# Value products by four units, a value projection ahead of the third transposes, gates ranked on 64 partitions, token sums on VectorE, stores on SP

## The edit

Five things. The token sums of the gates are taken by VectorE from the banks of the transposed rows, and no longer by 16 TensorE products; the sigmoid's exponential is taken earlier. The ranks of the 32 gates of both batch entries are taken on 64 partitions (two small products bring the rows out and back) and no longer by 32x32 comparisons on two partitions; the eight projections are spread in another order between these steps, all ahead of the mixing. In units of layer 0 with odd number, half of the next value projection moves ahead of the third transposes. In layer 1 the value products run for four units together, every fourth s, with six slots of probabilities (one of them in x's own rows, once those are stored) in place of four. SP starts the stores of q and k rows to the scratch and of x to the output; GpSimd did both.

```diff
-        def dve_part(dve, x_ready):
+        def dve_part(dve, x_ready, sums, sums_done):
...
+            for n in range(2 * DC):
+                c, b = n // 2, n % 2
+                dve.tensor_reduce(sums[:, c, b:b + 1], banks[n][:, :], AX, ALU.add).then_inc(sums_done, 1)
...
-                row = g[:, 8:9, :].to_broadcast([B, E0, E0])
-                col = g[:, 8, :].rearrange("b (e o) -> b e o", o=1).to_broadcast([B, E0, E0])
-                link(dve.tensor_tensor(cmp1[:, :, :], row, col, ALU.is_gt))
-                link(dve.tensor_tensor(cmp2[:, :, :], row, col, ALU.is_equal))
-                dve.wait_ge(loaded_sel, 80)
-                link(dve.tensor_tensor(cmp2[:, :, :], cmp2[:, :, :], below[:, :, :], ALU.mult))
-                link(dve.tensor_tensor(cmp1[:, :, :], cmp1[:, :, :], cmp2[:, :, :], ALU.add))
-                link(dve.tensor_reduce(g[:, 11, :], cmp1[:, :, :], AX, ALU.add))
+                low(0)
+                each = banks[4][0:B * E0, 0:E0]
+                dve.wait_ge(spread_out, 1)
+                dve.wait_ge(loaded_sel, 96)
+                dve.tensor_tensor(ranks[:, 0, :], each, own_col, ALU.mult).then_inc(rank_step, 1)
+                dve.wait_ge(rank_step, 1)
+                dve.tensor_reduce(rank[:, 0:1], ranks[:, 0, :], AX, ALU.add).then_inc(rank_step, 1)
...
+                dve.tensor_scalar(ranks[:, 3, :], own_col, rank[:, 1:2], None, ALU.mult).then_inc(rank_step, 1)
+                low(1)
...
-                for c in range(DC):
-                    for b in range(B):
-                        for j in range(TS):
-                            mm = pe.matmul(banks[4][:, c * B + b:c * B + b + 1],
-                                           xn[:, b * TS + j, c * P:(c + 1) * P], ones[:, 0:1],
-                                           start=(j == 0), stop=(j == TS - 1))
-                mm.then_inc(rep_done, 1)
                 pe.wait_ge(lo_done, 2 * DC)
                 project(0)
...
-                for n in range(1, len(FIRST_BANKS)):
+                project(1)
+                pe.wait_ge(gate_step, 8)
+                pe.wait_ge(loaded_sel, 96)
+                pe.matmul(banks[4][0:B * E0, 0:E0], gate_sel[:, :], g[:, 8, :], start=True, stop=True).then_inc(spread_out, 1)
+                project(2)
+                pe.wait_ge(rank_step, 6)
+                pe.matmul(banks[4][0:B, 2 * E0:3 * E0], back_sel, ranks[:, 3, :], start=True, stop=True).then_inc(ranked, 1)
+                for n in (3, 4):
                     project(n)
-                pe.wait_ge(gate_step, 22)
+                pe.wait_ge(gate_step, 17)
                 pe.transpose(banks[4][0:E0, 0:B], g[:, 15, :], ident[0:B, 0:B]).then_inc(r_turned, 1)
+                project(5)
                 pe.wait_ge(r_sp_done, 3)
...
+                for n in range(len(FIRST_BANKS), 2 * UNITS):
+                    project(n)
...
-                for n in range(len(FIRST_BANKS), 2 * UNITS):
-                    project(n)
...
                     if project:
                         project_qk(u, i + 1, r + QK_USE[u], u % 2)
+                    if u % 2 and project:
+                        project_v(u // 2, i + 1, r + V_USE[u // 2], (0,))
                     att.turn(pe, U, u, 2)
...
                     if u % 2 and project:
-                        project_v(u // 2, i + 1, r + V_USE[u // 2])
+                        project_v(u // 2, i + 1, r + V_USE[u // 2], (1,))
...
-                def weigh_v(duo, part):
-                    us = (2 * duo, 2 * duo + 1)
-                    b = duo % B
-                    for kt in ([0], [1, 2, 3])[part]:
+                def weigh_v(quad, part):
+                    us = range(QUAD * quad, QUAD * (quad + 1))
+                    for kt in (2 * part, 2 * part + 1):
...
                 for s in range(UNITS1):
-                    if s >= 3:
-                        weigh_v((s - 3) // 2, (s - 3) % 2)
+                    weighs = s > QUAD and s % QUAD == 1
+                    if weighs:
+                        weigh_v(s // QUAD - 1, 0)
                     if s + 2 < UNITS1:
                         scores(s + 2)
+                    if weighs:
+                        weigh_v(s // QUAD - 1, 1)
...
-                        if n == 0 and u >= SLOTS:
-                            act.wait_ge(pv_done, 2 * ((u - SLOTS) // 2) + 2)
+                        if n == 0 and u >= PSLOTS:
+                            act.wait_ge(pv_done, 2 * ((u - PSLOTS) // QUAD + 1))
+                        elif n == 0 and u == PSLOTS - 2:
+                            act.wait_ge(rows_blanked, 32)
+                        elif n == 0 and u == PSLOTS - 1:
+                            act.wait_ge(out_stored, 64)
...
             def second_sp(sp):
+                for n in range(4):
+                    sp.wait_ge(biased1, 2 * n + 2)
+                    sp.dma_start(out[2 * n * P:(2 * n + 2) * P, :].rearrange("(t p) d -> p t d", p=P),
+                                 xs[:, 2 * n:2 * n + 2, :]).then_inc(out_stored, 16)
...
-                pool.wait_ge(biased1, NT)
-                for n in range(4):
-                    pool.dma_start(out[2 * n * P:(2 * n + 2) * P, :].rearrange("(t p) d -> p t d", p=P),
-                                   xs[:, 2 * n:2 * n + 2, :]).then_inc(out_stored, 16)
...
+            for head in range(2):
+                sp.wait_ge(pool_rows[head], 16 * 4)
+            for m in range(DC):
+                for k in range(2):
+                    sp.wait_ge(ring1_free, low_count(1, m, k))
+                    for which in range(2):
+                        sp.dma_start(scratch[k, which, m * P:(m + 1) * P, :], qk1[which][:, k, m, :].bitcast(F32))\
+                          .then_inc(stored_rows[m], 16)
             second_sp(sp)
```

More of the change, by code:

```diff
@@ L480, in build @@
     tile_e = place("tile_expert", [P, TILES], I32)
-    o_rows = [None, place("pv_rows1", [P, PAIRS1 // 2, S])]
+    o_kept = [None, place("pv_rows1", [P, PAIRS1 // 2 - 1, S]), None]
+    probs_T.append(place("probs1_T4", [P, SCORES]))
     l1_end = at_offset[0]
-    assert l1_end <= nc.sbuf_top - 4 * E1 * IC * D - 1056, l1_end
+    assert l1_end <= nc.sbuf_top - 4 * E1 * IC * D, l1_end
+    probs_T.append(xs[:, :, :].rearrange("p t d -> p (t d)")[:, 0:SCORES])
+    PSLOTS = len(probs_T)
     at_offset[0] = small_end
     w1_all = place("w_gate_up", [P, E1, DC, 2 * INNER])
-    o_rows[0] = place("pv_rows0", [P, PAIRS1 // 2, S])
+    o_kept[0] = place("pv_rows0", [P, PAIRS1 // 2, S])
     at_offset[0] = tok_at
@@ L598, in build @@
         gs = sbuf(st1, "gating_scalars", [B, 8])
-        cmp1, cmp2 = (xn[0:B, k * TS:(k + 1) * TS, :].rearrange("b t d -> b (t d)")
-                      .rearrange("b (e j) -> b e j", e=E0) for k in range(2))
-        below = att.probs[0][0:B, 0:E0 * E0].rearrange("b (e j) -> b e j", e=E0)
+        token_sums = sbuf(st1, "token_sums", [P, DC, B])
+        gate_sel = sbuf(st1, "gate_sel", [B, B * E0])
+        gate_rows = sbuf(st1, "gate_rows", [B * E0, 2 * E0 + B])
+        below, own_col, back_sel = gate_rows[:, 0:E0], gate_rows[:, E0:2 * E0], gate_rows[:, 2 * E0:]
+        ranks = sbuf(st1, "gate_ranks", [B * E0, 4, E0])
+        rank = sbuf(st1, "gate_rank", [B * E0, 2])
         spread = raw[:, :, :].rearrange("p c n -> p (c n)").rearrange("p (t n) -> p t n", t=EH)
@@ L615, in build @@
         bias_scaled = sem("bias_scaled")
-        rep_done = sem("rep_done")
+        sums_done = sem("sums_done")
+        spread_out = sem("gates_by_row")
+        rank_step = sem("rank_step")
+        ranked = sem("ranked")
         gate_step = sem("gate_step")
@@ L650, in _ @@
                 sp.dma_start(gates[:, :], ins["gates"]).then_inc(loaded_sim, 16)
-                for tile, name in ((below, "below"), (sel_half[:, :], "sel_half"), (sel_tile[:, :], "sel_tile"),
+                for tile, name in ((gate_sel[:, :], "gate_sel"), (gate_rows[:, :], "gate_rows"), (sel_half[:, :], "sel_half"), (sel_tile[:, :], "sel_tile"),
                                    (same_h[:, :], "same_h"), (mask[:, :], "after")):
@@ L675, in _ @@
                 pool.memset(mask_row[:, 0:S - P], 0.0).then_inc(consts_done, 1)
-                pool.wait_ge(loaded_sel, 80)
+                pool.wait_ge(loaded_sel, 96)
                 pool.tensor_scalar(mask_row[:, S - P:S], mask[:, :], MASKED, 1.0, ALU.mult, ALU.mult)\
@@ L700, in _ @@
                 ln_act(act)
+                act.wait_ge(loaded_sim, 32)
+                act.activation(g[:, 3, :], gates[:, :], ACT.Exp, scale=-1.0).then_inc(gate_act, 1)
                 act.wait_ge(bias_scaled, 1)
                 high(0)
-                act.wait_ge(gate_step, 2)
+                act.wait_ge(gate_step, 4)
                 act.activation(g[:, 2, :], g[:, 1, :], ACT.Sqrt).then_inc(gate_act, 1)
                 act.activation(gs[:, 1:2], gs[:, 0:1], ACT.Sqrt).then_inc(gate_act, 1)
-                act.wait_ge(loaded_sim, 32)
```

(99 more changed lines are left out.)

21 lines of the change are left out of this document (3 added, 18 removed).

## What the kernel has to compute

```python
# layer 0, feed-forward: per batch entry, gates mix 32 experts' weights
seq_rep = mean(hidden, axis=1)
logits = normed(seq_rep) @ normed(sim_matrix) - sigmoid(gates)
gated = relu(logits); mask = gated > 0; inactive = sum(mask, axis=1) == 0
_, fb_idx = top_k(logits, 16)                  # used where a row is inactive
routing = softmax(where(mask > 0, gated, -max))
combined = einsum('be,bteh->bth', routing, v_all * mask)
# layer 0: 16 heads of 128; layer 1: 16 heads of 16, with ALiBi; both causal
p = softmax(where(causal, q @ k.T * scale + alibi, -max)); out = (p @ v) @ Wo + bo
# layer 1, feed-forward: each token goes to 2 of 8 experts
y = (silu(gate) * up) @ down_proj.T
```

## The kernel as it stood

| what | us |
|---|---|
| median of three timed runs | 736.62 |
| time of the profiled execution | 733.3 |
| its span | 731.4 |
| PE busy | 673.8 (92%) |
| DVE busy | 405.5 (55%) |
| ACT busy | 321.5 (44%) |
| POOL busy | 245.0 (33%) |
| L1146 PE, products of probs_T and v, x256 | 44.1 |
| L1362 DVE, maxima of layer 1, x128 | 59.1 |
| L1285 ACT, exponentials of layer 1, x96 | 43.6 |

### Profiler output for the unedited kernel

The page is one execution under the profiler, slowest core; times in us unless marked ns, Lnnn a source line. Parts: engine busy times, 40 slices in busy tenths (PEclk is TensorE's granted clock), DMA queues, the critical chain, the costliest instruction groups (busy, mean ns, idle before and its releaser), DMA issues.

```text
span 731.4 us, 12685 instructions
## 1 busy us (share of the span) xinstructions
PE 673.8 (92%) x3946; PEld 531.0 (73%) x3946; DVE 405.5 (55%) x1173; ACT 321.5 (44%) x726; POOL 245.0 (33%) x355
## 2 busy tenths in 40 slices
PE   4788899999999999999999799998999999999992
PEld 4577788888888889888898687665666567666661
DVE  5544566666666666666666776777665253222221
ACT  2303555555455564555554634465556321222220
POOL 5600525234262351614415439304400022223331
PEclk9979999999999999999999998599999999999997
DMA  9301861001010020100000007867762022443322
GB/s 294 101 0 53 248 255 43 16 1 57 0 43 14 0 57 0 43 14 0 14 0 8 1 19 162 300 174 232 227 176 77 8 37 32 70 58 55 54 30 22
DMA packets 32025, 54.85 MB, mean 75 GB/s; under 512 B 6062, under 2 KB 21838, under 8 KB 30448
## 3 DMA queue, kind: packets, MB, share of 16 engines
q1 hardware_dynamic: 23616, 33.72, 15.9%
q0 software_dynamic: 7216, 12.23, 8.3%
q10 hardware_dynamic: 1152, 8.39, 3.5%
HBM read 37.50 MB, written 14.72 MB: 71 GB/s over the span
## 4 chain that ended last, share of the span: by engine, by line
PE 70%; DVE 7%; issue 4%; ACT 4%; DMA 2%; SPq 2%; POOL 0%; DVEq 0%; ACTq 0%; POOLq 0%
PE bank L34 12%; PE bank L36 11%; PE bank L1203 11%; PE bank L35 11%; PE bank L1223 5%; PE bank L1146 5%; PE bank L240 3%; PE bank L1096 3%; PE bank L1130 3%; ACT probs L257 2%; PE bank L1114 2%; DVE probs_T_lo L284 2%; DVE bank L272 1%; PE bank L1214 1%; ACT qk_T_hi L428 1%
## 5 line engine op out<-in xcount | busy, mean ns | idle before, releaser
L294 POOL TENSOR_SCALAR probs<-probs,recip 128x512 f32<-128x512 f32 (+3 forms) x128 | 66.2, 536 | 196.6 <-DVE recip L278 196.6
L1203 PE MATMUL bank<-w_gate_up,tile_T 128*128 x184 | 86.9, 594 | 0.0
L1067 POOL DMA_INDIRECT out_x<-expert_out,expert_out_id x23 | 35.9, 1562 | 146.0 <-DVE expert_out L1525 103.8
L257 ACT ACTIVATE probs<-bank,neg_max 128x512 f32<-128x512 f32 (+3 forms) x128 | 66.4, 525 | 40.4 <-DVE neg_max L272 36.9
L272 DVE CUSTOM_DVE_ANT_0 bank<-bank,mask_row 128x512 f32<-128x512 f32 (+3 forms) x128 | 60.6, 516 | 32.7 <-PE bank L36 31.2
L1362 DVE CUSTOM_DVE_ANT_0 bank<-bank,mask_row 128x512 f32<-128x512 f32 (+3 forms) x128 | 59.1, 523 | 31.4 <-PE bank L1096 31.2
L431 DVE SCALAR_TENSOR_TENSOR qk_T_lo<-bank,biases,qk_T_hi 128x512 fp32r<-128x512 f32 x64 | 47.4, 748 | 36.8 <-ACT qk_T_hi L428 36.8
L240 PE MATMUL bank<-ident,probs 128*128 128x128 f32 x320 | 46.4, 276 | 17.4 <-DVE probs_T_lo L284 15.1
L264 ACT ACTIVATE probs_T_hi<-bank 128x512 fp32r<-128x512 f32 (+1 forms) x96 | 47.1, 530 | 31.0 <-PE bank L240 31.0
L428 ACT ACTIVATE qk_T_hi<-bank,biases 128x512 fp32r<-128x512 f32 x64 | 44.2, 690 | 35.9 <-PE bank L36 35.2
L284 DVE TENSOR_TENSOR probs_T_lo<-bank,probs_T_hi 128x512 fp32r<-128x512 f32 (+1 forms) x96 | 54.2, 592 | 6.8 <-ACT probs_T_hi L264 6.8
(11 more groups left out here) (290 smaller groups left out, 1684.9 us busy)
## 6 DMA issues: line engine op xcount, KB each, us to landing
w_gate_up<-in_w_gate_up ACTq DMA_DIRECT2D x8, 1024.0 KB, 5.7
qk_raw<-in_w_qk SPq DMA_DIRECT2D x16, 256.0 KB, 2.6
w_down<-in_w_down SPq DMA_DIRECT2D x4, 1024.0 KB, 14.3
q_rows<-head_rows SPq DMA_DIRECT2D x48, 64.0 KB
k_rows<-head_rows SPq DMA_DIRECT2D x48, 64.0 KB
moe_rows<-blank SPq DMA_DIRECT2D x1, 2967.0 KB, 13.5
tile_rows<-moe_rows SPq DMA_DIRECT2D x23, 129.0 KB, 2.1
v_raw<-in_w_v SPq DMA_DIRECT2D x8, 256.0 KB, 2.8
```

The costliest lines, as they stand in the source:

```text
L257: act.activation(self.probs[u % 2][:, P_AT[q]:P_AT[q] + (q + 1) * P], SCORE_BANK[q], ACT.Exp, bias=self.neg_max[:, u % 2, q:q + 1], scale= ...
L294: pool.tensor_scalar(row, row, self.recip[:, u % 2, q:q + 1], 1.0, ALU.mult, ALU.mult)\
L1203: mm = pe.matmul(GU_BANKS[k % 2][h][:, :], x_T[k % 2][:, c, :], w1_all[:, bass.ds(e, 1), c, h * INNER:(h + 1) * INNER] .rearrange("p o n - ...
```

## Expected

TensorE, busy for 92% of the span, was taken to bound the kernel. From 736.6 us, 7 for the gates, 7 for layer 0's attention and 10 for layer 1's were subtracted, giving about 713 us, between 702 and 727.

## Measured

Faster: a run takes 3.3% less time than it did.

| what | before | changed |
|---|---|---|
| median, us | 735.83 (4 runs, 733.46 to 736.78) | 709.89 (4 runs, 706.45 to 716.17) |
| ratio to before | 1 | 0.9673, 95% interval 0.9628 to 0.9717 |
| profiled execution, span, us | 733.3, 731.4 | 710.06, 708.1 |
| PE busy, us | 673.8 | 658.9 |

The account below looks back on a forecast made before the run.

Parts of the forecast that it names:

- 7 us for the gates: Gates: dropping TensorE's token sums and moving projections forward saves 7 us of 14.5 us of sums and idle time.
- 7 for layer 0's units: Layer 0's attention: half a value projection fills the third transposes' 8.5 us of waits for the first bank, saving 7 us.
- 10 for layer 1's attention: Layer 1's attention: value products of four units overlap, saving 10 us of a possible 19 us over 16 pairs.
- I leave its length alone: Gates' chain: comparisons go, but two TensorE trips and three evictions come in, so no change of length was booked.
- the chain starts about 4 us earlier: Gates: without the token sums on TensorE, the chain starts about 4 us earlier, after VectorE's own reductions.
- I take 10 of the 19 us: Layer 1's attention: 10 us booked, as VectorE's loop holds three units in four and head loads have less time.
- Slower by late head rows and a low clock: Layer 1: late stores and head loads idle TensorE, twelve more units at the lower clock, 741 us; chance of slower 0.06.
- The stores: Stores on SP ahead of the first head loads: may cost a microsecond or two, within layer 1's booked 10 us.

## Review

### Why the prediction came out right in the total, and where it was wrong inside it

The prediction was 713 us, in the range of 702 to 727; measured were 709.89. Its sum had three terms, 7 us for the gates, 7 for layer 0's units and 10 for layer 1's attention. Between the profiled executions the three stages became 8.6, 10.3 and 3.3 us shorter, and the expert tiles 1.1. So the total held because the first two terms were too small by about as much as the third was too large, and that it came so close is in part luck.

- **The main cause of the gain is that TensorE no longer stands idle in the gates and in layer 0.** With the new gates and the value projection ahead of the third transposes alone, and layer 1 untouched, the kernel took 712.13 us beside 736.95 before, a ratio of 0.9659 (0.9589 to 0.9730); the whole change has 0.9673 (0.9628 to 0.9717).
- **Layer 0: right in the mechanism, the term mis-sized.** The prediction said that half a value projection fills the wait ahead of the third transposes, and took 7 of the 8.5 us that the middle iterations show. The stage became 10.3 us shorter. In the middle iterations the waits fell from 8.5 to 1.0 us, and over the whole stage, whose first and last iterations have the wait too, from 15.1 to 6.0. With the projection put back whole behind the value products, the stage was 12.0 us longer than in the changed kernel and the time 725.05 us.
- **The gates: 7 us said, 8.6 measured; the step "I leave its length alone" failed.** It speaks of the chain of small VectorE steps, from the norms of the token sums to the transposed gates, that TensorE waits for. That the chain starts about 4 us earlier held: 4.5 us, once the profiles are taken in which the normalisations of rows ahead of it ended alike (norms at 21.55 us with the new gates, at 26.04 with the old ones). But the chain also became some 3 us shorter (11.2 us from the norms to the transposed gates, for 14.3 and 14.4): five steps of 1.21 us over 1,024 elements on two partitions became six of about 0.2 us over 32 elements on 64 partitions. With the two trips through TensorE, the part from the last step of the logits to the mask of the inactive rows takes 3.2 us, where it took 7.3. Only 2.3 us of the stage came back when the token sums alone were put back on TensorE (one run): the projections behind them then took 0.39 us a product from 27 us on, and not from 30.5 on. Why they do is not shown, as the granted clock reads 1.00 throughout. And a gain that the prediction did not have is the clock behind the chain: the mixing took 9.84 us at a granted clock of 0.73 after the idle time, and now takes 7.31 at 1.00.
- **Layer 1: the step that failed is "I take 10 of the 19 us".** The prediction let the value products of four units overlap, which saves TensorE 19 us, and gave up 9 of them, to the loop of VectorE and ScalarE and to later head rows (the rows of queries and keys that come back by DMA into four slots). The products do overlap, as was said: those of four units take 2.43 us, where those of two took 2.41. In the steady part the loop holds nothing: with the loads of head rows left out, four units take 11.25 us, 2.81 each, about the 2.8 that was worked out for TensorE alone. It is the late head rows that the term had too small. With their loads left out the stage took 112.2 us with products by four and 123.6 by two, a gain of 11.4; with them it was 122.8 to 126.1 us in four profiled kernels by four, and 126.1 and 123.6 in two by two. No gain is left that can be told from this spread.
- **How the gain goes.** A slot is loaded again only when its last head is done, and a faster loop leaves the transfer less time: four units lie between a slot's last use and its next, and they took 13.58 us by two and take 11.25 by four. In the one wait that was followed through the queue, the rows were there 11.9 us after their slot had come free, 2.42 us too late. In the changed kernel TensorE's products waited 5.2 us in all for head rows, against 0.9 in the kernel with the new gates and the value projection alone. The clock then fell to its lower level. Over the windows of 6 us from 486 to 540 us, the shortfall of the granted clock from 1.00 sums to 8.5 us in the changed kernel, and to none in the other. Together the two are enough for the 10.6 us by which the stage is shorter without the loads (112.2 for 122.8). The shorter products could have saved 18.6 us (8 times the 2.33 us by which four units are shorter without loads); of this 7 us do not come even without the loads. The first five units and what leads to the sixth take 33.5 us by four and 33.6 by two, much of it at the lower clock; the units from there to the last take 73.7 us for 86.4; and from there to the first expert product it is 5.0 us, at the lower clock, for 3.5 at the full one. Before that last fall TensorE waits 1.1 us for ScalarE. Whether more slots or earlier loads would bring the gain back was not run.
- **Slower by late head rows and a low clock** was the way that the prediction named for the other side, at 741 us. It is what happened in layer 1, but it took back that stage's gain and no more. Late stores had no part in it that can be shown.
- **The stores.** Started by SP ahead of the first head loads, they were said to cost a microsecond or two. With them back on GpSimd the kernel took 713.44 us, whose interval (0.9634 to 0.9722) is that of the change: no difference can be shown.

### What to carry to other kernels

A wait that comes back in every iteration is worth its length times its count over the whole stage, and work that needs nothing from it fills it almost free: look for such work first. Before a term is booked for less TensorE work, ask how long a slot's refill takes and how much time the faster loop leaves it; here four slots nearly sufficed at 3.4 us a unit (0.9 and 2.0 us of waits in two profiles) and not at 2.8 (5.2 us). And a wait on TensorE is paid twice where the clock falls behind it, as here, where four products took 1.52 us for 0.87 behind a wait of 2.42: price the stretch after it at the lower level too.

### What the runs showed that had not been expected

VectorE's eight normalisations of rows took 3.15 us in the profile of the kernel before and 5.87 us in that of the changed one, with the same instructions. Timelines of VectorE and GpSimd, before:

```profile
8.54 3.15 DVE L165 TENSOR_SCALAR xnorm<-x_rows,mean_var,std 128x256 f32<-128x256 f32 x8
...
10.04 0.73 POOL L396 TENSOR_SCALAR qk_raw<-qk_raw 128x128 f32<-128x128 f32 x2 [6.84 <-DMA qk_raw<-in_w_qk]
```

and changed:

```profile
8.63 5.87 DVE L165 TENSOR_SCALAR xnorm<-x_rows,mean_var,std 128x256 f32<-128x256 f32 x8
...
8.06 0.65 POOL L399 TENSOR_SCALAR qk_raw<-qk_raw 128x128 f32<-128x128 f32 x2 [4.86 <-DMA qk_raw<-in_w_qk]
```

GpSimd's splitting of the weights began 2 us earlier in the second, as its load had landed earlier, and ran beside VectorE: the normalisations' median went from 408 to 703 ns, the longest from 851 to 1430 ns. The Trainium skill (SBUF — State Buffer, "SBUF: two separate sides") says that VectorE, in its two-port modes among others, and GpSimd share one pair of ports under an exclusive lock. The longer times beside GpSimd agree with this, but no run here shows the mode of the normalisations or changes the lock by itself. It is not the change's doing: in seven of the eight profiles, one of a kernel with the old gates among them (first transposes at 82.2 us), the splits began at 8.0 to 8.6 us and the normalisations took 5.8 to 5.95. So the profile of before has its rows normalised some 2.7 us earlier than the others, and the two profiles of old gates begin layer 0's transposes at 81.3 and 82.2 us. Beside the second, the new gates are worth 9.5 us and not 8.6.
